# Normalised tiles in 11 slots, five ahead, and the first group's sums copied by ScalarE

## The chip, the cores and the metric

The kernel runs on the 8 cores of one Trainium2 chip. Each core computes one batch element, without talking to the others. The metric is the device time of the slowest core in microseconds.

## What is computed

A layer of pre-normalised linear attention and a feed-forward part whose inputs and weight are quantised in blocks of 32:

```python
def _L0_attn_ref(x, W_qkv, W_proj, b_proj):
    qkv = (x @ W_qkv.T).reshape(B, N, 3, h, d).transpose(2, 0, 3, 1, 4)
    q, k, v = (qkv[0], qkv[1], qkv[2])
    q = jnp.exp(-0.5 * jnp.square(q))
    k = jnp.exp(-0.5 * jnp.square(k))
    kv = jnp.einsum('bhnd,bhne->bhde', k, v)
    k_sum = k.sum(axis=2)
    z = 1.0 / (jnp.einsum('bhnd,bhd->bhn', q, k_sum) + 1e-06)
    out = jnp.einsum('bhnd,bhde,bhn->bhne', q, kv, z)
    return out.transpose(0, 2, 1, 3).reshape(B, N, C) @ W_proj.T + b_proj

def _L0_ffn_ref(x, weight, bias):
    xd = (xq * xs[..., None]).reshape(x2.shape)   # _mx_quantize, blocks of 32
    wd = (wq * ws[..., None]).reshape(w2.shape)
    return xd @ wd.T + bias

x = x + _L0_attn_ref(_layernorm(x), W_qkv, W_proj, b_proj)
x = x + _L0_ffn_ref(_layernorm(x), weight, bias)
```

The input is 8 x 4096 x 1024 in float32, with 16 heads of 64; one core has 4096 tokens.

## The kernel before

The 4096 tokens are 32 tiles of 128. Each engine's program is written out by hand, in the order in which it runs; semaphores join them. The work has two halves.

**First half: statistics over all tokens.** Instead of v, the kernel sums G = k^T · LN(x) over all tokens, and multiplies by W_v once at the end. The tiles are taken in six groups that begin at `STARTS = (0, 4, 10, 16, 22, 27, NT)`. For each group there is a *k phase* and a *g phase*:

- VectorE computes mean and variance of a tile (`stats1`, lines 630 to 633) and normalises it to bf16 in a slot of `ring` (`norm1`, line 640). `ln_step(n)` is `norm1(n)` and then `stats1(n + 2)`. ScalarE makes the reciprocal root between the two (`rstd1`, lines 826 and 828).
- SP has the normalised tile transposed by DMA into `lnT` (line 306), and then loads the x tile four further on (line 285). Tiles 0 to 3 are transposed by TensorE instead.
- k phase: for each tile TensorE computes k in two halves, 8 matmuls each (`k_unit`, line 394). ScalarE squares and takes the exponential into `kts` slots (`k_half`, lines 839 and 844), GpSimd adds the result to the sum of k (`k_accumulate`, line 962).
- g phase: 16 units, one for each half h and each chunk c of 128 channels (`g_unit`, line 406); a unit has one matmul for each tile of the group and reads the normalised slots. VectorE takes each unit out of PSUM (`g_evict`): a copy for group 0 (line 654), an addition to `gt` for the others (line 656), and to bf16 for the last (line 660). Six PSUM banks are used in turn; TensorE waits for a bank's eviction before it writes it again (`bank_free`).

A normalised slot is free when its group's g phase is over. With `LNS = 9` slots `norm1(n)` waits for the group of tile n - 9, and `kts` slots lie behind them.

Between these steps VectorE quantises the feed-forward weight, a block row of 128 at a time: `quant_w(j)`, j from 0 to 7, five operations (lines 664 to 672). SP transposes each one into `wd` (`wd_transpose(j)`, line 297) and loads the next (`wf_load`, line 293).

In the last group the weights of the second half are loaded by GpSimd's queue: `wq` (line 975) after the accumulation of tile 25 and when all eight transposes of `wd` have landed, since it overwrites their staging; `wp` (line 980) after that of tile 28 and when all 32 tiles are normalised, since it overwrites the x tiles; `wv` (line 969) when k is done. The g phase of the last group has the first q tiles between its units.

**Second half: per tile.** q (line 455), projection (line 484) and feed-forward (line 499), 16 matmuls each, on a TensorE that is nearly always busy; the other engines normalise, quantise and add. Slots of `ring` hold the biases, q and transposed tiles there (`bp_bc`, `bf_bc`, `qtm`, `qT`, `xdT`).

Of the kernel before, what the change touches and what calls it, by code (L numbers as in the profile page):

```python
# [7 lines left out]
F32 = mybir.dt.float32  # L8
# [3 lines left out]
AF = mybir.ActivationFunctionType  # L12
# [6 lines left out]
FIRST = 4  # L19
STARTS = (0, 4, 10, 16, 22, 27, NT)  # L20
NG = len(STARTS) - 1
LNS = 9
KS = 6


def build_nc():
# [47 lines left out]
    def slot(i, n=1):  # L74
        return ring[:, i * D:(i + n) * D]

    bp_bc, bf_bc = slot(0, 2).bitcast(F32), slot(2, 2).bitcast(F32)
    wpv = xa[:].bitcast(BF16)
    kvT = ksr[:]
    qk = kacc[:]  # L80
# [105 lines left out]
    def gts(u):  # L186
        return gt[:, 512 * u:512 * (u + 1)]
# [10 lines left out]
        return wq[:, (4 + j % 2) * D:(5 + j % 2) * D]  # L198

    def qtm(n):  # L200
        return slot(5 + n % 4)

    def qT(n):
        return slot((14, 15, 16, 9)[n % 4])

    def xdT(n):
        return slot(10 + n % 3)

    def l2s(n):
        return xa[:, (n % 2) * D:(n % 2 + 1) * D]  # L210
# [72 lines left out]
    def sync_program(e):  # L283
# [6 lines left out]
        def wf_load(j):  # L290
            if j >= 2:
                e.wait_ge(wfq, j - 1)
            e.dma_start(out=l2w(j), in_=wf_d[128 * j:128 * (j + 1), :]).then_inc(wf_s[j % 2], 16)

        def wd_transpose(j):
            e.wait_ge(wfq, j + 1)
            e.dma_start_transpose(
                out=wd[:].rearrange("p (c o) -> p c o", c=8)[:, :, 128 * j:128 * (j + 1)],
                in_=xdw(j)).then_inc(wtr[j % 2], 16)
# [3 lines left out]
        for n in range(NT):  # L303
            e.wait_ge(nrm, n + 1)
            if n >= FIRST:
                e.dma_start_transpose(out=chunks(lnt(n)), in_=lns(n)).then_inc(ltr[n % 4], 16)  # L306
            if n + 4 < NT:
                load1(n + 4)
            if n == 4:
                wf_load(0)  # L310
                wf_load(1)
            for g in range(1, 5):
                if n == (STARTS[g] + 4 if g > 1 else STARTS[2]):
                    wd_transpose(2 * g - 2)
                    if g < 4:
                        wf_load(2 * g)
                if n == STARTS[g + 1]:
                    wd_transpose(2 * g - 1)
                    if g < 4:
                        wf_load(2 * g + 1)  # L320

        def store(n):
            e.dma_start(out=out_d[128 * n:128 * (n + 1), :], in_=xs2(n)).then_inc(sto[n % 8], 16)
# [291 lines left out]
    def vector_program(e):  # L615
# [32 lines left out]
        def g_evict(g, h, c):  # L648
            u = 8 * h + c
            i = unit_no[("g", g, h, c)]  # L650
            p = bank[banks[i]]
            e.wait_ge(gmm, g_count(g, h, c))
            if g == 0:
                e.tensor_copy(gts(u), p).then_inc(gev, 1)
            elif g < NG - 1:
                e.tensor_tensor(gts(u), p, gts(u), ALU.add).then_inc(gev, 1)
            else:
                if u in (1, 3, 5, 9):
                    e.drain()
                e.tensor_tensor(gtb(u), p, gts(u), ALU.add).then_inc(gev, 1)  # L660
# [25 lines left out]
        stats1(3)  # L686
        norm1(2)
        norm1(3)
        for c in range(8):
            g_evict(0, 0, c)  # L690
        stats1(4)
        stats1(5)
        ln_step(4)
        for c in range(8):
            g_evict(0, 1, c)
            if c == 1:
                ln_step(5)
            if c == 5:
                ln_step(6)
        for g in range(1, NG):  # L700
            s, end = STARTS[g], STARTS[g + 1]
            for n in range(s + 3, end):
                ln_step(n)
                if 1 < g < NG - 1 and n == s + 3:
                    quant_w(2 * g - 2)
            if g == 1:
                quant_w(0)
            if g == NG - 1:
                break
            quant_w(2 * g - 1)  # L710
            for h in range(2):
                for c in range(8):
                    g_evict(g, h, c)
                    if 8 * h + c in (3, 7, 11):
                        ln_step(end + (8 * h + c) // 4)

        den = tr[:, 192:256].bitcast(F32)

# [103 lines left out]
    def scalar_program(e):  # L822
# [23 lines left out]
        def q_exp(u):  # L846
# [5 lines left out]
                e.wait_ge(qtr[n % 4], 16 * (n // 4))  # L852
            e.activation(qtm(n)[:, 512 * h:512 * (h + 1)], sqs(u), AF.Exp, scale=-0.5).then_inc(qex, 1)  # L853

        def norm2(n):
            q = n % 4
            e.wait_ge(rs1, n + 1)
            e.activation(nm[:, q:q + 1], rsum[:, q:q + 1], AF.Copy, bias=0.0, scale=-1.0 / D)  # L858
            e.drain()
            if n >= 2:  # L860
                e.wait_ge(xq, n - 1)
            e.activation(l2s(n), xs2(n), AF.Square, bias=nm[:, q:q + 1], accum_out=ssq[:, q:q + 1])
            e.drain()
            e.activation(lv[:, q:q + 1], ssq[:, q:q + 1], AF.Ln, bias=eps5[:], scale=1.0 / D)
            e.drain()
            e.activation(rstd[:, q:q + 1], lv[:, q:q + 1], AF.Exp, scale=-0.5)
            e.drain()
            e.activation(nb[:, q:q + 1], nm[:, q:q + 1], AF.Identity, scale=rstd[:, q:q + 1])
            e.drain()
            e.activation(l2s(n), xs2(n), AF.Identity, bias=nb[:, q:q + 1],  # L870
                         scale=rstd[:, q:q + 1]).then_inc(nr2, 1)
# [9 lines left out]
        evict_ln(3)  # L881
        for n in range(FIRST):
            k_half(0, n)
        k_half(1, 0)
        k_half(1, 1)
        rstd1(4)
        k_half(1, 2)
        k_half(1, 3)
        rstd1(5)
        rstd1(6)  # L890
        rstd1(7)
        rstd1(8)
        for g in range(1, NG):
            s, end = STARTS[g], STARTS[g + 1]
            for n in range(s, end):
                k_half(0, n)
                k_half(1, n)
                if n == s and n + 5 < NT:
                    rstd1(n + 5)
                if s + 2 <= n < end - 2 and n + 4 < NT:  # L900
                    rstd1(n + 4)
            if g < NG - 1:
                for n in range(end + 2, min(end + 5, NT)):
                    rstd1(n)

        def merge_evict(c):
            e.wait_ge(mcm, c + 1)
# [38 lines left out]
    def gpsimd_program(e):  # L946
# [17 lines left out]
        for n in range(NT):  # L964
            if n == NT - 1:

                e.wait_ge(kmm, 2 * NT)
                for h in range(2):
                    e.dma_start(out=wa[:, 4096 * h:4096 * (h + 1)], in_=wv_d[:, h, :]).then_inc(wv_s[h], 16)
            k_accumulate(n)  # L970
            if n == STARTS[NG - 1] - 2:
                e.wait_ge(wtr[0], 64)
                e.wait_ge(wtr[1], 64)
                for i in range(4):
                    e.dma_start(out=wq[:, 2048 * i:2048 * (i + 1)].rearrange("p (c o) -> p c o", c=2),
                                in_=wq_d[:, 2 * i:2 * i + 2, :]).then_inc(wq_s[i], 16)
            if n == NT - 4:
                e.wait_ge(nrm, NT)
                for i in range(4):
                    e.dma_start(out=wpv[:, 2048 * i:2048 * (i + 1)].rearrange("p (c o) -> p c o", c=2),  # L980
                                in_=wp_d[:, 2 * i:2 * i + 2, :]).then_inc(wp_s[i], 16)
# [82 lines left out]
```

## Time and profile before

| | |
|---|---|
| median of 3 runs | 638.93 us (636.66 to 638.96) |
| profiled execution | 643.52 us |
| its span on the slowest core, core 3 | 642.0 us |
| spans of all cores | 631.0, 618.5, 618.8, 642.0, 617.3, 631.7, 616.0, 621.4 us |
| TensorE busy, core 3 | 578.7 us (90%) |
| VectorE busy, core 3 | 495.5 us (77%) |
| ScalarE busy, GpSimd busy | 289.7 us (45%), 297.6 us (46%) |

A span goes from a core's first to its last instruction. The profile is of one execution, and of its slowest core unless another is named. In its rows, PE is TensorE, DVE VectorE, ACT ScalarE, POOL GpSimd and SP SyncE; L394 is line 394 of the kernel. A row of a timeline gives the start in us, the duration in us, and what ran (output<-inputs, shape, how many in a row); in brackets stands how long the engine was idle before and what ended that. Rows of matmuls that follow each other overlap by a little, so starts are the ones to subtract. "DMA lnT<-ring" is the landing of a transposed tile.

### The profile page before, as it was taken

The numbers are of one execution on the slowest core, as the hardware profiler recorded it, in microseconds if no ns is written. First come the engines' busy times: TensorE is split into PE (matmuls) and PEld (weight loads), VectorE is DVE, ScalarE is ACT, GpSimd is POOL, SyncE is SP. The second block draws the span as 40 slices with busy tenths as digits, with TensorE's granted clock in tenths as the row PEclk, the third lists the DMA queues.
The fourth block names the chain that finished last, engine by engine and source line by source line (L and its number), as shares of the span: only waits on it lengthen the run. The fifth ranks groups of instructions, "written<-read, shape, count | busy, mean of one in ns | idle before, by whom it ended". The sixth has DMA issues, their size and how long they took to land.

```text
span 642.0 us, 9340 instructions; the slowest of 8 cores (616.0 to 642.0 us)
## 1 busy us (share of the span) xinstructions
PE 578.7 (90%) x2704; PEld 261.6 (41%) x2704; DVE 495.5 (77%) x660; ACT 289.7 (45%) x561; POOL 297.6 (46%) x153
## 2 busy tenths in 40 slices
PE   2999996996999923799999999999999999999886
PEld 1444442442444411345444444444444444444333
DVE  5299989599598900047699999999998999999975
ACT  3447235135135121322674655646464555546452
POOL 2045314216105231202776575756656575756563
PEclk9999998999999976799999999999999999999999
DMA  8759196286193599667335565554656465555434
GB/s 201 192 129 231 30 255 130 80 196 149 20 200 93 115 133 122 30 125 185 111 117 137 145 179 132 165 150 147 165 144 180 127 172 132 164 136 161 98 82 164
DMA packets 120961, 90.26 MB, mean 141 GB/s; under 512 B 105424, under 2 KB 105424, under 8 KB 120656
## 3 DMA queue, kind: packets, MB, share of 16 engines
q1 hardware_dynamic: 118464, 79.71, 50.8%
q0 software_dynamic: 2448, 9.96, 9.2%
q8 instruction: 23, 0.38, 0.3%
q14 instruction: 26, 0.21, 0.1%
HBM read 55.57 MB, written 16.78 MB: 113 GB/s over the span
## 4 chain that ended last, share of the span: by engine, by line
PE 70%; DMA 12%; DVE 6%; DVEq 4%; SPq 3%; issue 2%; ACTq 1%; ACT 1%; POOL 0%; POOLq 0%
PE mm L455 17%; PE att L484 16%; PE ffp L499 15%; DMA lnT<-ring 8%; PE att L406 5%; PE ffp L406 4%; DVEq L632 4%; PE mm L406 3%; PE mm L394 3%; DMA wa<-wk 2%; PE ffp L394 2%; PE att L394 1%; SPq L306 1%; ACTq L840 1%; DMA ring<-xa 1%
## 5 line engine op out<-in xcount | busy, mean ns | idle before, releaser
L962 POOL TENSOR_TENSOR kacc<-kacc,ring 128x1024 f32<-128x1024 f32 x30 | 68.2, 2275 | 147.8 <-ACT ring L844 147.6
L993 POOL TENSOR_TENSOR ring<-ring,zr 128x1024 bf16<-128x1024 bf16 x32 | 60.8, 1901 | 125.8 <-DVE zr L734 125.8
L484 PE MATMUL att<-wa,ring 128*128 128x512 bf16 x512 | 115.7, 379 | 1.7 <-DVE gt L771 1.6
L455 PE MATMUL mm<-wq_sb,lnT 128*128 128x512 bf16 x512 | 116.4, 379 | 0.0
L499 PE MATMUL ffp<-wd_sb,ring 128*128 128x512 bf16 x464 | 106.6, 383 | 2.3 <-DMA ring<-xa 2.3
L985 POOL TENSOR_TENSOR gt<-gt,ring 128x1024 f32<-128x1024 f32 x32 | 75.4, 2359 | 8.7 <-DMA ring<-bffn 8.7
L989 POOL TENSOR_TENSOR gt<-gt,ring 128x1024 f32<-128x1024 f32 x32 | 75.5, 2359 | 4.1 <-ACT xa L870 4.1
L484 PEld LDWEIGHTS att<-wa,ring 128*128 128x128 bf16 x512 | 49.9, 98 | 62.6 <-issue 2.6
L455 PEld LDWEIGHTS mm<-wq_sb,lnT 128*128 128x128 bf16 x512 | 50.0, 98 | 60.2
L499 PEld LDWEIGHTS ffp<-wd_sb,ring 128*128 128x128 bf16 x464 | 45.7, 99 | 58.7 <-issue 5.4
L394 PE MATMUL mm<-wa,lnT 128*128 128x512 bf16 x192 | 47.3, 401 | 18.3 <-DMA lnT<-ring 17.8
L394 PE MATMUL ffp<-wa,lnT 128*128 128x512 bf16 x160 | 41.5, 418 | 20.4 <-DMA lnT<-ring 19.8
L858 ACT ACTIVATE nm<-rsum 128x1 f32<-128x1 f32 x32 | 6.5, 203 | 117.3 <-DVE gt L771 117.3
L771 DVE SCALAR_TENSOR_TENSOR gt<-att,gt 128x1024 f32<-128x1024 f32 x32 | 39.1, 1222 | 11.4 <-PE att L484 11.3
L406 PE MATMUL att<-ring 128*128 128x512 bf16 x198 | 46.0, 379 | 0.9 <-ACT ring L844 0.9
L826 ACT ACTIVATE lv<-mv,eps 128x1 f32<-128x1 f32 x32 | 9.3, 290 | 81.4 <-DVE mv L633 81.4
L853 ACT ACTIVATE ring<-sqb 128x512 bf16<-128x512 f32 x64 | 40.3, 630 | 8.3
L849 ACT ACTIVATE sqb<-mm 128x512 f32<-128x512 f32 x64 | 37.1, 580 | 13.2 <-PE mm L455 13.2
L730 DVE TENSOR_REDUCE tr<-kacc 128x16 f32<-128x1024 f32 x32 | 39.3, 1228 | 4.6 <-issue 0.5
L844 ACT ACTIVATE ring<-sqb 128x512 bf16<-128x512 f32 x64 | 40.3, 630 | 5.5
L726 DVE TENSOR_TENSOR kacc<-ring,kvp 128x1024 f32<-128x1024 bf16 x32 | 39.1, 1220 | 2.9
L870 ACT ACTIVATE xa<-gt,nb,rstd 128x1024 f32<-128x1024 f32 x32 | 39.7, 1241 | 2.4 <-issue 0.3
(103 smaller groups left out, 797.1 us busy)
## 6 DMA issues: line engine op xcount, KB each, us to landing
gt<-x SPq DMA_DIRECT2D x32, 512.0 KB, 4.1
out<-gt SPq DMA_DIRECT2D x31, 512.0 KB, 2.9
xa<-x SPq DMA_DIRECT2D x29, 512.0 KB, 5.3
wq_sb<-wf SPq DMA_DIRECT2D x8, 512.0 KB, 6.2
wa<-wk POOLq DMA_DIRECT2D x4, 512.0 KB, 14.1
wq_sb<-wq POOLq DMA_DIRECT2D x4, 512.0 KB, 12.2
xa<-wp POOLq DMA_DIRECT2D x4, 512.0 KB, 25.7
wa<-wv POOLq DMA_DIRECT2D x2, 1024.0 KB, 10.9
```

What stands on the lines that cost most here:

```text
L394: m = e.matmul(bank[banks[i]], lnT_tile(c, n), w_half(wa, c, h), start=(c == 0), stop=(c == 7))
L406: m = e.matmul(bank[banks[i]], lns(n)[:, 128 * c:128 * (c + 1)], kts(n)[:, 512 * h:512 * (h + 1)], start=(n == first), stop=(n == end - 1))
L455: m = e.matmul(mm[h], lnT_tile(c, n), w_cols(wq, c, 512 * h), start=(c == 0), stop=(c == 7))
L484: m = e.matmul(bank[2 + g], qT(n)[:, 128 * c:128 * (c + 1)], w_half(wa, c, g), start=(c == 0), stop=(c == 7))
L499: m = e.matmul(bank[4 + g], xdT(n)[:, 128 * c:128 * (c + 1)], w_cols(wd, c, 512 * g), start=(c == 0), stop=(c == 7))
L844: e.activation(kts(n)[:, 512 * h:512 * (h + 1)], sqs(k), AF.Exp, scale=-0.5).then_inc(kex, 1)
L853: e.activation(qtm(n)[:, 512 * h:512 * (h + 1)], sqs(u), AF.Exp, scale=-0.5).then_inc(qex, 1)
L870: e.activation(l2s(n), xs2(n), AF.Identity, bias=nb[:, q:q + 1], scale=rstd[:, q:q + 1]).then_inc(nr2, 1)
L962: e.tensor_tensor(ksr[:] if n == NT - 1 else kacc[:], kacc[:], kts(n), ALU.add).then_inc(kac, 1)
L985: e.tensor_tensor(xs2(n), xs2(n), bp_bc, ALU.add).then_inc(xb, 1)
L989: e.tensor_tensor(xs2(n), xs2(n), bf_bc, ALU.add).then_inc(xf, 1)
L993: e.tensor_tensor(heads(qtm(n)), heads(qtm(n)), zs(n).broadcast_to([128, 16, 64]), ALU.mult).then_inc(qzd, 1)
```

## The change

The normalised tiles get 11 slots instead of 9, with the `kts` slots behind them, and the tiles of the second half move to other slots. Tiles are normalised five ahead of the group's end instead of three. In each group the two quantisations now both come before the g phase's evictions, with one step between them, in group 4 too. SP's transposes of the weight blocks stand in pairs behind tile s + 7. The copies of group 0's sums move from VectorE to ScalarE, with the roots of tiles 4, 5, 7 and 8 between them. GpSimd issues the `wp` loads after tile 26 instead of tile 28.

```diff
-LNS = 9
-KS = 6
+LNS = 11
+AHEAD = 5
...
-    bp_bc, bf_bc = slot(0, 2).bitcast(F32), slot(2, 2).bitcast(F32)
+    bp_bc, bf_bc = slot(5, 2).bitcast(F32), slot(7, 2).bitcast(F32)
...
-        return slot(5 + n % 4)
+        return slot(n % 4)
...
-        return slot((14, 15, 16, 9)[n % 4])
+        return slot((4, 10, 16, 13)[n % 4])
...
-        return slot(10 + n % 3)
+        return slot((9, 11, 12)[n % 3])
...
# sync_program
-            if n == 4:
+            if n == 7:
                 wf_load(0)
                 wf_load(1)
-            for g in range(1, 5):
-                if n == (STARTS[g] + 4 if g > 1 else STARTS[2]):
-                    wd_transpose(2 * g - 2)
-                    if g < 4:
-                        wf_load(2 * g)
-                if n == STARTS[g + 1]:
-                    wd_transpose(2 * g - 1)
-                    if g < 4:
-                        wf_load(2 * g + 1)
+            for g in range(1, NG - 1):
+                if n == STARTS[g] + AHEAD + 2:
+                    for j in range(2 * g - 2, 2 * g):
+                        wd_transpose(j)
+                        if j + 2 < 8:
+                            wf_load(j + 2)
...
# vector_program
-        for c in range(8):
-            g_evict(0, 0, c)
         stats1(4)
         stats1(5)
-        ln_step(4)
-        for c in range(8):
-            g_evict(0, 1, c)
-            if c == 1:
-                ln_step(5)
-            if c == 5:
-                ln_step(6)
-        for g in range(1, NG):
+        for n in range(4, 8):
+            ln_step(n)
+        done = 8
+        for g in range(1, NG - 1):
             s, end = STARTS[g], STARTS[g + 1]
-            for n in range(s + 3, end):
-                ln_step(n)
-                if 1 < g < NG - 1 and n == s + 3:
-                    quant_w(2 * g - 2)
-            if g == 1:
-                quant_w(0)
-            if g == NG - 1:
-                break
+            while done < s + AHEAD + 2:
+                ln_step(done)
+                done += 1
+            quant_w(2 * g - 2)
+            ln_step(done)
+            done += 1
             quant_w(2 * g - 1)
             for h in range(2):
                 for c in range(8):
                     g_evict(g, h, c)
-                    if 8 * h + c in (3, 7, 11):
-                        ln_step(end + (8 * h + c) // 4)
+                    if 8 * h + c in (3, 7, 11) and done < min(end + AHEAD, NT):
+                        ln_step(done)
+                        done += 1
...
# scalar_program
+        def first_sum(h, c):
+            e.wait_ge(gmm, g_count(0, h, c))
+            e.activation(gts(8 * h + c), bank[banks[unit_no[("g", 0, h, c)]]], AF.Copy,
+                         bias=0.0).then_inc(gev, 1)
...
+        for c in range(8):
+            first_sum(0, c)
+            if c in (1, 4):
+                rstd1(4 + c // 4)
         k_half(1, 0)
         k_half(1, 1)
-        rstd1(4)
+        rstd1(6)
         k_half(1, 2)
         k_half(1, 3)
-        rstd1(5)
-        rstd1(6)
-        rstd1(7)
-        rstd1(8)
+        for c in range(8):
+            first_sum(1, c)
+            if c in (1, 4):
+                rstd1(7 + c // 4)
+        done = 9
...
-                if n == s and n + 5 < NT:
-                    rstd1(n + 5)
-                if s + 2 <= n < end - 2 and n + 4 < NT:
-                    rstd1(n + 4)
-            if g < NG - 1:
-                for n in range(end + 2, min(end + 5, NT)):
-                    rstd1(n)
+                late = end + AHEAD + 2 if n == end - 1 else s + AHEAD + (2, 3, 4)[min(n - s, 2)]
+                while done < min(late, NT):
+                    rstd1(done)
+                    done += 1
...
# gpsimd_program
-            if n == NT - 4:
+            if n == STARTS[NG - 1] - 1:
                 e.wait_ge(nrm, NT)
```

In the changed program L306 and L297 keep their numbers, L962 is L960, L975 is L973 and L980 is L979.

GpSimd's order where the weights of the second half are issued; wa, wq_sb and xa are the places of wv, wq and wp, and a wait for nrm is one for normalised tiles. Before:

```order
L962 TENSOR_TENSOR kacc<-kacc,ring 128x1024 [waits kex,kac] x25
L975 DMA wq_sb<-wq 128x2048 [waits wtr0,wtr1]
L975 DMA wq_sb<-wq 128x2048 x3
L962 TENSOR_TENSOR kacc<-kacc,ring 128x1024 [waits kex,kac] x3
L980 DMA xa<-wp 128x2048 [waits nrm]
L980 DMA xa<-wp 128x2048 x3
```

Now:

```order
L960 TENSOR_TENSOR kacc<-kacc,ring 128x1024 [waits kex,kac] x25
L973 DMA wq_sb<-wq 128x2048 [waits wtr0,wtr1]
L973 DMA wq_sb<-wq 128x2048 x3
L960 TENSOR_TENSOR kacc<-kacc,ring 128x1024 [waits kex,kac]
L979 DMA xa<-wp 128x2048 [waits nrm]
L979 DMA xa<-wp 128x2048 x3
```

One accumulation lies between the two sets of loads, where three lay.

SP's order at the end of the first half, from tile 26 on; L306 transposes a normalised tile, L297 a block of the weight (the last two, j = 6 and 7), and wfq is the count of quantised blocks. Before:

```order
L306 DMA_TRANSPOSE lnT<-ring 128x8x128 [waits nrm]
L285 DMA xa<-x 128x1024
L297 DMA_TRANSPOSE wd_sb<-wq_sb 128x8x128 [waits wfq]
L306 DMA_TRANSPOSE lnT<-ring 128x8x128 [waits nrm]
L285 DMA xa<-x 128x1024
L297 DMA_TRANSPOSE wd_sb<-wq_sb 128x8x128 [waits wfq]
L306 DMA_TRANSPOSE lnT<-ring 128x8x128 [waits nrm] x4
```

Now:

```order
L306 DMA_TRANSPOSE lnT<-ring 128x8x128 [waits nrm]
L285 DMA xa<-x 128x1024
L306 DMA_TRANSPOSE lnT<-ring 128x8x128 [waits nrm]
L285 DMA xa<-x 128x1024
L306 DMA_TRANSPOSE lnT<-ring 128x8x128 [waits nrm] x2
L297 DMA_TRANSPOSE wd_sb<-wq_sb 128x8x128 [waits wfq] x2
L306 DMA_TRANSPOSE lnT<-ring 128x8x128 [waits nrm] x2
```

The last weight block was transposed behind tile 27, with four tiles to come; now it stands behind tile 29, and tiles 30 and 31 are the only ones after it.

## Rows read from the trace of the kernel before

**Rows 1.** The page's head, and TensorE's busy tenths in 40 slices.

```profile
span 642.0 us, 9340 instructions; the slowest of 8 cores (616.0 to 642.0 us)
PE   2999996996999923799999999999999999999886
```

**Rows 2.** Timeline of TensorE, core 3: where k and g phases begin, and two waits.

```profile
88.05 3.62 PE L394 MATMUL att<-wa,lnT 128*128 128x512 bf16 x16
...
116.71 2.75 PE L406 MATMUL att<-ring 128*128 128x512 bf16 x12
...
137.43 3.62 PE L394 MATMUL mm<-wa,lnT 128*128 128x512 bf16 x16
...
165.13 2.75 PE L406 MATMUL mm<-ring 128*128 128x512 bf16 x12
...
185.85 3.62 PE L394 MATMUL ffp<-wa,lnT 128*128 128x512 bf16 x16
...
204.78 2.32 PE L406 MATMUL att<-ring 128*128 128x512 bf16 x10
...
222.05 3.62 PE L394 MATMUL mm<-wa,lnT 128*128 128x512 bf16 x16
...
241.04 5.81 PE L394 MATMUL ffp<-wa,lnT 128*128 128x512 bf16 x16 [11.92 <-DMA lnT<-ring]
261.06 6.04 PE L394 MATMUL mm<-wa,lnT 128*128 128x512 bf16 x16 [14.21 <-DMA lnT<-ring]
...
270.39 2.32 PE L406 MATMUL att<-ring 128*128 128x512 bf16 x10
```

**Rows 3.** Timeline of TensorE, core 1: the k phase of group 5.

```profile
core 1 of [0, 1, 2, 3, 4, 5, 6, 7], span 618.5 us
...
222.68 3.62 PE L394 MATMUL mm<-wa,lnT 128*128 128x512 bf16 x16
...
247.98 2.32 PE L406 MATMUL att<-ring 128*128 128x512 bf16 x10
```

**Rows 4.** DMA queues of core 1, 222 to 232 us: packets, MB, share.

```profile
q0 software_dynamic: 456, 1.67, 99.6%
q1 hardware_dynamic: 284, 0.07, 6.1%
```

**Rows 5.** The page's count of DMA packets, core 3, whole span.

```profile
DMA packets 120961, 90.26 MB, mean 141 GB/s; under 512 B 105424, under 2 KB 105424, under 8 KB 120656
```

**Rows 6.** DMA issues and landings: L306 on core 3, L306 at 220.6 on core 1, L975, L980.

```profile
DMA to landing us min/median/max: 3.0/3.7/36.2
...
DMA to landing us min/median/max: 14.4/14.4/14.4
...
L975 POOL DMA_DIRECT2D wq_sb<-wq x4: 535/560/615, 218.9 to 220.6; - x4
...
DMA to landing us min/median/max: 7.4/12.2/15.8
...
L980 POOL DMA_DIRECT2D xa<-wp x4: 547/562/575, 232.8 to 234.4; - x4
...
DMA to landing us min/median/max: 22.6/25.7/29.0
```

**Rows 7.** The page's groups: ScalarE squares q out of PSUM.

```profile
L849 ACT ACTIVATE sqb<-mm 128x512 f32<-128x512 f32 x64 | 37.1, 580 | 13.2 <-PE mm L455 13.2
```

**Rows 8.** Timeline of VectorE, core 3: a quantisation's ends, a step, two evictions.

```profile
199.22 1.22 DVE L664 TENSOR_REDUCE small<-wq_sb 128x32 f32<-128x1024 f32 x1
...
202.85 2.87 DVE L672 TENSOR_TENSOR wq_sb<-y,small 128x1024 bf16<-128x1024 fp8e4 x1 [0.43 <-issue]
...
214.55 0.81 DVE L640 TENSOR_SCALAR ring<-xa,mv,rstd 128x1024 bf16<-128x1024 f32 x1
...
216.75 1.26 DVE L656 TENSOR_TENSOR gt<-ffp,gt 128x512 f32<-128x512 f32 x2
```

**Rows 9.** Timeline of SP: the last transpose of a weight block is issued.

```profile
212.77 1.22 SPq L297 DMA_TRANSPOSE wd_sb<-wq_sb  x1
```

More of the change, by code:

```diff
@@ L652, in g_evict @@
             e.wait_ge(gmm, g_count(g, h, c))
-            if g == 0:
-                e.tensor_copy(gts(u), p).then_inc(gev, 1)
-            elif g < NG - 1:
+            if g < NG - 1:
                 e.tensor_tensor(gts(u), p, gts(u), ALU.add).then_inc(gev, 1)
```

## The prediction

> **What bounds the kernel now.** I read the head of the page first [rows 1]: the spans of the cores run from 616 to 642 us, and the time is that of the slowest, core 3. Its profiled execution took 643.52 us, 1.5 more than the span; that is 4.6 us above the median of the three runs, 638.93, so my sum is made against 642.0 and 643.52, not against the median.
>
> The page's row of slices [rows 1] shows TensorE busy from end to end in the second half of the span, and the holes, down to 2 and 3 tenths, in the first half. What a change can win lies there, so I went to TensorE's timeline [rows 2]. The first half alternates: a k phase (line 394, 16 matmuls per token tile) and a g phase (line 406, 16 units of one matmul per tile of the group). The g phase of group 4 runs from 204.78 to 222.05, 17.27 us for 80 matmuls, or 0.216 us each. So a tile of the k phase should take 16 x 0.216 = 3.45 us, six tiles 20.7 and five 17.3. They take more: group 2 from 88.05 to 116.71 is 28.7 (8.0 lost), group 3 from 137.43 to 165.13 is 27.7 (7.0 lost), group 4 from 185.85 to 204.78 is 18.9 (1.7 lost), and group 5 from 222.05 to 270.39 is 48.3 (31.1 lost). Sum: 47.8 us. Every long wait there ends with a DMA that writes lnT: the transposed tile is late.
>
> The cores differ in the last group alone. Core 1 takes 25.3 us for the same k phase, 222.68 to 247.98 [rows 3], and loses 8.0 where core 3 loses 31.1; the difference of 23.1 is nearly the whole of 642.0 - 618.5. So there are two costs: late normalisation in groups 2 to 4, and, in group 5, transposes that are slow to land.
>
> Why they are slow is in the DMA view of core 1 while the wq loads run [rows 4]: in 10 us the queue of the loads (q0) moved 456 packets and the queue of the transposes (q1) 284, 3.67 KB against 0.25 KB each. Both have work, and they take turns about packet by packet, so a transpose gets one small packet for each large one. The page counts 105,424 small packets [rows 5]; the program has 98 transposes (28 of tiles in the first half, 8 of the feed-forward weight, 32 of q, 30 of the second normalisation), so one is about 1,076 packets. At 456 turns in 10 us it needs 23.6 us beside a load and 3 to 4 us alone. The landings say the same [rows 6]: transposes of line 306 take 3.7 us in the median, 36.2 at most; the one that core 1 issued just behind the wq loads took 14.4, as long as the last of those loads needed.
>
> **The change, part by part.**
>
> ScalarE takes the 16 copies of group 0. One costs 0.58 us there by the nearest row [rows 7], a squaring of the same shape out of PSUM. TensorE makes a sum in 4 x 0.216 = 0.86 us, so ScalarE keeps up: 8 copies and two reciprocal roots are under 6.9 us. It takes them when it had nothing to do, and the squares behind it start no later. What can go wrong: the root for tile 4 stands between copies 2 and 3 and waits for the statistics of a tile just loaded; if it is late, the PSUM banks are, and TensorE stands. The nearest row for that is far, the 8.0 that group 2 lost to late tiles. On the other side VectorE, rid of the copies, normalises tiles 4 to 8 early, which can only help group 1, by no more than those 8.0. I take nothing, since the copies fit.
>
> Groups 1 to 4: with 11 slots, tiles up to five past the group have their slot before the group's sums end, and the code normalises them in the previous g phase. Tiles s to s+4 are ready when the k phase begins, and tile s+5 is the first thing that VectorE does in it: needed 17.3 us later, landed after 1 + 3.7. All waits of groups 2 to 4 go: 8.0 + 7.0 + 1.7 = 16.7 us. What covers this is that VectorE keeps up. It has three steps of 2.2 us, 214.55 to 216.75, and two quantisations of 6.5, 199.22 to 205.72 [rows 8] in a k phase, 19.6 us against 20.7, and then 16 sums of 0.63 and three steps in a g phase, 16.7 against 20.7. It begins on the sums a little late, and six PSUM banks (7.8 us of TensorE) absorb that.
>
> Group 5. Let G be the start of the g phase of group 4. Before, the second quantisation ended at 205.72, 19.9 us after the k phase began, with two steps ahead of it; now there are three, so 22.1, and as the k phase takes 17.3, that is G + 4.8. The last weight transpose is issued then, and no longer behind tile 27. Before, 6.1 us lay between its issue at 212.77 [rows 9] and the first wq load at 218.9 [rows 6]; so wq is now issued at G + 10.9. Tile 30 is normalised after four sums, G + 4.8 + 2.5 + 0.8 = G + 8.1: it lands at about G + 12, just ahead of the loads' first packets, and is needed at G + 27.6. Tile 31 follows at G + 11.4, after the loads were issued. POOL now runs one accumulation between wq and wp instead of three and asks for the same 32 tiles, so wp is issued at about G + 15, long before wq has landed (15.8 us [rows 6]): q0 has no pause until about G + 40. Tile 31 has to crawl: 23.6 us and the 3 of an unhindered landing, G + 38. It is needed at G + 17.3 + 13.8 = G + 31.1. That leaves a wait of 7, and the 16 matmuls behind the wait took 6.04 instead of 3.62 [rows 2], 2.4 more: 9.5, say 10 us in place of core 3's 31.1.
>
> The Trainium skill, "DMA: Bandwidth & Descriptors", section "Queues, rings and completion order", states that a DMA engine changes between queues only after a whole packet, typically of 9 to 17 descriptors. If each of the 1,076 records were one descriptor, a turn would carry 9 of them or more and tile 31 would land in time; the sum would be the one of the second case below. The trace shows fewer than one for each large packet, and I go by that.
>
> Bounds of this term: nothing, if tile 31 gets through ahead of the loads; at most about 27, if tiles 30 and 31 both crawl on a core where wq and wp take as long as on core 3. There wp was issued at 232.8 and took 29.0 to land, so 44 us from the first wq load: G + 55, less 31.1, and 2.4.
>
> Lines of the other slots (the broadcast biases, q and its transposes) only move inside the ring; each new slot is free at the point where the old one was, so they cost nothing. The second half is TensorE's and stays.
>
> **Sum**: 642.0 - 47.8 + 10 = 604.2 for core 3. The slowest of eight cores will not be the average one; I add 1.3. With the 1.5 around the span: 607 us, 36.5 below the profiled execution and 32 below the median.
>
> **The rivals.**
>
> Tile 31 is on time. For it: VectorE has been faster in some quantisations, and 1 or 2 us decide whether it is issued before the loads. Against: it waits for eight sums, the loads for none. Time: 642.0 - 47.8 + 1.5 = 596. Chance 0.15.
>
> Both last tiles crawl. For it: tile 30 has but 1 or 2 us before the first load packets, and the loads now follow each other, while before a pause between wq and wp let three tiles through. On an ordinary core two tiles are through once q0 is empty, at G + 42: 13 us lost, time 609; on a core like core 3, 27 lost, time 622. Something from 612 to 627 has chance 0.24.
>
> The lead is not kept. ScalarE computes the roots between its squares, and waits for statistics; if VectorE falls behind by a step, the waits of groups 2 to 4 stay and only the last group gains. Time: 643.5 less 4 to 12, about 635. Against it: the loads of VectorE above. Chance 0.05; with a gain within 0.5%, 0.03 more.
>
> Slower than before: VectorE's sums come too late for the PSUM banks. Both quantisations now stand in front of the group's 16 sums, without exception, and GpSimd's accumulations run beside them. From a delay of 7.8 us after the g phase begins, each microsecond more is lost in each of four groups. To undo the gain of some 37 us it would take 9 us per group, that is three steps and two quantisations of about 37 us instead of 19.6: time 645. Chance 0.03.
>
> **The numbers.** A measurement of this kernel tells 0.5%, about 3.2 us, from no change. My forecast, 600 to 612 with 607 the likeliest, has chance 0.50. The range of 597 to 622 takes in most of the first two rivals: outside remain the very early tile 31, the worst crawl, and the last two cases, together 0.2. Faster by over 0.5%: 0.50 + 0.15 + 0.24 + 0.05 = 0.94; within 0.5%: 0.03; slower: 0.03.
>
> **What would show it.** Right: k phases of groups 1 to 3 at 20.7 us and of group 4 at 17.3; no wait for lnT before group 5; there one wait, for tile 31 alone, of some 7 us on every core, that ends while wp is still moving; the g phase of group 4 with no wait for a sum. Wrong in its first half: waits for lnT or for VectorE's sums in groups 2 to 4. Wrong in its second: a wait for tile 30, or none, or one that ends only with wp. And the forecast fails altogether if some core shows again a loss of 20 us or more in group 5.

## The result and the profile after

The changed kernel takes 608.53 us in the median of four runs (607.91 to 609.2), against 637.79 us for the kernel before (four runs, 633.29 to 638.96). The ratio is 0.9554, with an interval of 0.9504 to 0.9604: 29 us, or 4.5%, faster. Medians and ratios, here and below, are taken over the executions in which neither half of the chip's cores lags at a lower granted clock and which lie within 1.5% of the kernel's fastest. The profiled execution took 608.57 us. The page's head and its row of TensorE's tenths answer to [rows 1].

```profile
span 607.0 us, 9338 instructions; the slowest of 8 cores (601.6 to 607.0 us)
PE   1999999999999968999999999999999999999876
```

One hole is left, in slices 15 and 16 of 40, about 212 to 243 us, and the cores now lie within 5.4 us of each other, where 26 lay between them. The timeline of TensorE on the slowest core, 6, shows the hole. It is to be read like [rows 2], with line 392 for the k phase and line 404 for the g phase: the first row is the start of the g phase of group 4, G.

```profile
190.61 2.32 PE L404 MATMUL att<-ring 128*128 128x512 bf16 x10
...
207.88 3.62 PE L392 MATMUL mm<-wa,lnT 128*128 128x512 bf16 x16
211.33 3.62 PE L392 MATMUL att<-wa,lnT 128*128 128x512 bf16 x16
214.78 3.62 PE L392 MATMUL ffp<-wa,lnT 128*128 128x512 bf16 x16
218.24 3.62 PE L392 MATMUL mm<-wa,lnT 128*128 128x512 bf16 x16
229.26 5.13 PE L392 MATMUL att<-wa,lnT 128*128 128x512 bf16 x16 [7.41 <-DMA lnT<-ring]
234.23 2.32 PE L404 MATMUL att<-ring 128*128 128x512 bf16 x10
```

Tiles 27 to 30 run without a wait; tile 31 comes 7.41 us late, and the k phase takes 234.23 - 207.88 = 26.35 us instead of 17.27. The core of the prediction's sum, core 3, loses the same way, and this row stands against the 31.1 us that [rows 2] showed there.

```profile
228.38 6.48 PE L392 MATMUL att<-wa,lnT 128*128 128x512 bf16 x16 [6.64 <-DMA lnT<-ring]
234.69 2.32 PE L404 MATMUL att<-ring 128*128 128x512 bf16 x10
```

The other hole is a small one in the g phase of group 1, 0.6 to 1.1 us on four cores and 0.2 or none on the others: a unit waits for VectorE to take its sum out of PSUM. Core 6:

```profile
77.52 2.75 PE L404 MATMUL ffp<-ring 128*128 128x512 bf16 x12 [0.63 <-DVE gt L652]
```

The same differences of starts, taken on all eight cores, give the lengths of the phases (lowest to highest core, in us; K is a k phase, G a g phase; G of groups 2 to 4 is 20.7, 20.7 and 17.3 in every kernel of this study). Without a wait K1 to K3 and G1 would be 20.7, K4 and K5 17.3.

| kernel | K1 | G1 | K2 | K3 | K4 | K5 |
|---|---|---|---|---|---|---|
| before | 21.2-25.1 | 20.7 | 27.5-28.7 | 25.2-28.8 | 18.8-19.0 | 22.8-48.3 |
| after | 20.7 | 21.0-22.0 | 20.7 | 20.7 | 17.3 | 24.8-27.2 |

On core 3 groups 2 to 4 give 16.6 us, group 5 gives 31.1 - 9.7 = 21.4, group 1 gives 0.6 in its k phase and takes 1.2 in its g phase: 37.4. The span fell by 642.0 - 605.2 = 36.8.

**Why tile 31 is late** stands in three views of core 6. SP issues the transposes of tiles 30 and 31 (line 306) at 197.3 and 203.1; the first lands in 3.2 us, the second in 25.8. GpSimd issues wq (line 973) from 198.1 and wp (line 979) from 203.6:

```profile
L306 SPq DMA_TRANSPOSE lnT<-ring x2: 1232/1360/1489, 197.3 to 203.1; - x2
...
DMA to landing us min/median/max: 3.2/14.5/25.8
...
L973 POOL DMA_DIRECT2D wq_sb<-wq x4: 547/562/572, 198.1 to 199.7; - x4
...
DMA to landing us min/median/max: 7.8/12.6/17.1
...
L979 POOL DMA_DIRECT2D xa<-wp x4: 547/561/573, 203.6 to 205.2; - x4
...
DMA to landing us min/median/max: 16.5/20.1/23.6
```

The last piece of wp lands at 205.2 + 23.6 = 228.8, tile 31 at 203.1 + 25.8 = 228.9; on every core tile 31 lands 0.1 to 0.3 us after the last of wp. The DMA view of core 6 (packets, MB, share of the queue of the loads, q0, and of the transposes, q1, as in [rows 4]) in six stretches: 203 to 208, 208 to 213, 213 to 218, 218 to 223, 223 to 227, 227 to 229.

```profile
q0 software_dynamic: 201, 0.76, 101.7%
...
q0 software_dynamic: 208, 0.73, 93.4%
q1 hardware_dynamic: 199, 0.05, 7.3%
...
q0 software_dynamic: 215, 0.81, 95.1%
q1 hardware_dynamic: 219, 0.06, 8.2%
...
q0 software_dynamic: 241, 0.86, 97.7%
q1 hardware_dynamic: 239, 0.06, 8.7%
...
q0 software_dynamic: 198, 0.75, 96.2%
q1 hardware_dynamic: 197, 0.05, 9.3%
...
q0 software_dynamic: 38, 0.09, 22.6%
q1 hardware_dynamic: 202, 0.04, 12.0%
```

For 5 us after the issue none of tile 31's packets moves. Then q1 moves 657 packets of 0.25 KB in 15 us, while q0 moves 664 of 3.6 KB: one for one. It stays so up to 227, with 197 against 198. The last 202 of the 1,056 go through in under 2 us, as q0 runs dry. Equal counts could also come of bursts, several packets of one queue and then as many of the other. The start times of the single packets speak against it: from 213 to 223 us a load packet starts in the 10 ns before the end of a small one 1.5 times for each small packet, where the neighbouring 10 ns have 0.3 to 0.6; another small one starts there 0.5 times, which is no more than around it. So each small packet is followed by a load packet.

**VectorE**, core 6, around G = 190.61: the last operation of the second quantisation, as the last row of one stands in [rows 8], then a normalisation of 0.81 us (tile 30) and one of 2.90 (tile 31).

```profile
192.90 1.23 DVE L668 TENSOR_TENSOR wq_sb<-y,small 128x1024 bf16<-128x1024 fp8e4 x1
194.04 1.28 DVE L652 TENSOR_TENSOR gt<-att,gt 128x512 f32<-128x512 f32 x2
...
196.44 0.81 DVE L638 TENSOR_SCALAR ring<-xa,mv,rstd 128x1024 bf16<-128x1024 f32 x1
...
200.12 2.90 DVE L638 TENSOR_SCALAR ring<-xa,mv,rstd 128x1024 bf16<-128x1024 f32 x1
202.94 1.27 DVE L652 TENSOR_TENSOR gt<-ffp,gt 128x512 f32<-128x512 f32 x2
```

### The profile page after: what moved, and what is told of

Same layout as the page of the kernel before. It is cut to its first block, busy times and chain, and to the rows that moved or that the text cites. A ratio compares the mean times of both kernels' runs of the same rounds, so it can differ in the third digit from the quotient of the medians.

```text
span 607.0 us, 9338 instructions; the slowest of 8 cores (601.6 to 607.0 us)
## 1 busy us (share of the span) xinstructions
PE 572.0 (94%) x2704; PEld 260.9 (43%) x2704; DVE 484.1 (80%) x644; ACT 298.4 (49%) x577; POOL 297.4 (49%) x153
## 4 chain that ended last, share of the span: by engine, by line
PE 81%; DMA 8%; DVE 4%; DVEq 2%; issue 1%; SPq 1%; ACT 1%; ACTq 1%; POOL 0%; POOLq 0%
PE mm L453 18%; PE att L482 17%; PE ffp L497 15%; PE att L404 6%; PE ffp L404 5%; PE mm L392 5%; DMA lnT<-ring 4%; PE att L392 4%; PE mm L404 4%; PE ffp L392 4%; DMA wa<-wk 2%; DMA xa<-x 1%; DVEq L630 1%; DVE y L666 1%; DVE ring L638 1%
## 5 line engine op out<-in xcount | busy, mean ns | idle before, releaser
L482 PE MATMUL att<-wa,ring 128*128 128x512 bf16 x512 | 117.1, 383 | 3.4 <-DMA ring<-ring 3.3
L960 POOL TENSOR_TENSOR kacc<-kacc,ring 128x1024 f32<-128x1024 f32 x30 | 68.1, 2271 | 106.3 <-ACT ring L834 105.7
L497 PE MATMUL ffp<-wd_sb,ring 128*128 128x512 bf16 x464 | 104.9, 379 | 2.3 <-DMA ring<-xa 2.3
L638 DVE TENSOR_SCALAR ring<-xa,mv,rstd 128x1024 bf16<-128x1024 f32 x32 | 40.7, 1270 | 7.6 <-ACT rstd L818 7.3
L392 PE MATMUL mm<-wa,lnT 128*128 128x512 bf16 x192 | 45.4, 390 | 0.9 <-DMA wa<-wk 0.9
L392 PE MATMUL att<-wa,lnT 128*128 128x512 bf16 x160 | 38.2, 392 | 7.6 <-DMA lnT<-ring 7.4
L839 ACT ACTIVATE sqb<-mm 128x512 f32<-128x512 f32 x64 | 37.1, 579 | 13.5 <-PE mm L453 13.5
```

Of the source, the lines that this page charges most:

```text
L392: m = e.matmul(bank[banks[i]], lnT_tile(c, n), w_half(wa, c, h), start=(c == 0), stop=(c == 7))
L482: m = e.matmul(bank[2 + g], qT(n)[:, 128 * c:128 * (c + 1)], w_half(wa, c, g), start=(c == 0), stop=(c == 7))
L497: m = e.matmul(bank[4 + g], xdT(n)[:, 128 * c:128 * (c + 1)], w_cols(wd, c, 512 * g), start=(c == 0), stop=(c == 7))
L638: e.tensor_scalar(lns(n), xs1(n), mv[:, 2 * q:2 * q + 1], rstd[:, q:q + 1], ALU.subtract, ALU.mult).then_inc(nrm, 1)
L960: e.tensor_tensor(ksr[:] if n == NT - 1 else kacc[:], kacc[:], kts(n), ALU.add).then_inc(kac, 1)
```

## The experiments

Three theories were at stake. Where do the last 8 to 10 us of group 5 come from: the crossing with the loads, turn by turn? What gave groups 2 to 4: the lead and its slots, or the order of VectorE's steps? And is the copy on ScalarE worth nothing? Each kernel was compared with the kernel before, on the same chip; its median and ratio are given, and the phases that it moved. The runs were spread over three chips, on which the kernel before took 634.8, 637.2 and 635.4 us, and the changed kernel was not run again beside them: between two kernels a difference of medians and one of ratios can disagree by 2 us, and the lengths of the phases, each from one profiled execution, are the third witness.

### wp issued after tile 28 again (changed kernel)

```diff
-            if n == STARTS[NG - 1] - 1:
+            if n == NT - 4:
```

> The changed kernel with one line undone: GpSimd asks for wp after tile 28 again, not after tile 26. My theory (a transposed tile gets one small packet per load packet, and goes through at once when the load queue is empty): wq has landed some 26 us after the g phase of group 4 begins, wp does not follow before 28, so tile 31 slips through the pause and lands before it is needed at 31.1. The wait of 5 to 8 us for tile 31 and its slow matmuls go: 608.5 - 9 = 599 to 600. Rival (the loads slow everything by their bytes, whatever their order; or tile 31 is late because VectorE is late): the wait stays at 5 us or more, 606 to 609.

599.19 us, ratio 0.9437 (0.9381 to 0.9494). K5 is 17.3 us on every core, with no wait for lnT. On core 6 tile 31 is issued at 202.9, as in the changed kernel, and wp at 218.5:

```profile
L306 SPq DMA_TRANSPOSE lnT<-ring x2: 1233/1506/1778, 197.2 to 202.9; - x2
...
DMA to landing us min/median/max: 3.1/8.4/13.6
...
L979 POOL DMA_DIRECT2D xa<-wp x4: 538/554/575, 218.5 to 220.1; - x4
...
q0 software_dynamic: 106, 0.37, 60.7%
q1 hardware_dynamic: 834, 0.21, 43.4%
```

The last two rows are its DMA queues from 213 to 216: as wq runs out (106 packets), q1 moves 834 in 3 us. So tile 31 needed the pause between the two sets of loads. The move of wp by two tiles, one part of the change, costs 608.53 - 599.19 = 9.3 us by the medians, 1.2% or some 7.5 us by the ratios, and 7.5 to 9.9 us by the cores' K5. No kernel of the study is faster than this one by more than the intervals.

### wq issued when tile 31 has landed (changed kernel)

```diff
                 e.wait_ge(wtr[1], 64)
+                e.wait_ge(ltr[3], ln_moved(NT - 1))
```

> The changed kernel, with wq (and so wp behind it) held back until the transpose of tile 31 has landed. My theory: tile 31, alone on the DMA engines, lands 3 to 4 us after its issue, some 16 us after the g phase of group 4 begins; nothing in group 5 waits for lnT; wq lands at about 31, and its first use is at 36.7 or so: 599 to 600, as in the run with wp after tile 28. Rival: wq comes too late for q, or accumulations queue behind it: a new wait of some us behind the first two sums of group 5, 601 to 606.

599.34 us, ratio 0.9432 (0.9367 to 0.9497), K5 17.3 on every core. Tile 31, with no load beside it, lands 3.0 us after its issue on core 4. The loads begin at 205.6 there, 7.5 us later than in the changed kernel, and that costs nothing; wp is again issued before wq has landed. So it is the crossing and nothing about tile 31 itself.

### The same loads in packets of 1 KB (changed kernel)

```diff
-                    e.dma_start(out=wq[:, 2048 * i:2048 * (i + 1)].rearrange("p (c o) -> p c o", c=2),
-                                in_=wq_d[:, 2 * i:2 * i + 2, :]).then_inc(wq_s[i], 16)
+                    c, o = 4 * (i // 2), 512 * (i % 2)
+                    e.dma_start(out=wq[:].rearrange("p (c o) -> p c o", c=8)[:, c:c + 4, o:o + 512],
+                                in_=wq_d[:, c:c + 4, o:o + 512]).then_inc(wq_s[i], 16)
```

and wp likewise.

> The changed kernel with wq and wp loaded in the same four pieces each, but cut by columns, so that a piece is made of runs of 1 KB in the on-chip memory instead of 4 KB: four times as many packets for the same bytes. Theory A (queues take turns packet by packet): tile 31 gets up to four times as many turns and crosses in some 6 us instead of 20, lands before it is needed, and the wait in group 5 goes, unless the shorter packets make the loads themselves longer: 599 to 602. Theory B (the load queue is served first, or the share goes by bytes): tile 31 lands only when wp has landed, as in the changed kernel, 606 to 612.

599.16 us, ratio 0.9413 (0.934 to 0.9485), K5 17.3 on every core. The moments of issue are as in the changed kernel, wp's too, but tile 31 lands after 13.5 us on core 0 (13.3 to 14.6 on the cores). Its queues from 208 to 213:

```profile
q0 software_dynamic: 627, 0.62, 96.2%
q1 hardware_dynamic: 515, 0.13, 41.1%
```

The loads still move at nearly full share, and tile 31 lands at 217.5, 16 us before the last of wp (206.8 + 27.1 = 233.9). With load packets of a quarter of the size, q1 moved 515 in 5 us instead of 199, again no more than one for each of q0's. Had the shares gone by bytes, q1 would have kept its old pace; it moved two and a half times as much. The turn is a packet, at 1 KB as at 4 KB: that is shown here without any change in when things are issued. The crossing took longer than the 6 us expected, since for 4 us none of its packets moved and the rest took 9. The price is that the last piece of wp took 27.1 us to land, not 23.6.

### wp held until tile 31 has landed (kernel before)

```diff
                 e.wait_ge(nrm, NT)
+                e.wait_ge(ltr[3], ln_moved(NT - 1))
```

> The kernel before, with one wait more: GpSimd asks for wp only when the transpose of tile 31 has landed. My theory: cores 0, 3 and 5 lost 18 to 31 us in group 5 because wp was issued while tiles 29 to 31 were still on their way; with wp held back every core loses what the others lost, 5.5 to 8, and the slowest core takes about 621 to 623 instead of 638. Rival (these cores are slow for another reason, for instance the memory they share): 635 to 638, with losses of 15 us and more in group 5 on some core.

625.71 us, ratio 0.9858 (0.9789 to 0.9926). K5 is 23.1 to 27.3 us; no core takes 35 or 48 any more. On core 3, the one of the 31.1:

```profile
240.27 6.13 PE L394 MATMUL ffp<-wa,lnT 128*128 128x512 bf16 x16 [7.33 <-DMA lnT<-ring]
246.25 3.62 PE L394 MATMUL mm<-wa,lnT 128*128 128x512 bf16 x16
```

Core 3 now loses 10.0 us in group 5. So of its 31.1 us of loss about 21 came from transposes that met wp, and the rest is tile 29, which still crosses wq. The time is some 4 us above what was expected, because the slowest core is now one that loses in groups 1 to 3 (K1 up to 26.2, K2 up to 28.6), of which the expectation, built from core 3, took no account.

### A lead of three (changed kernel)

```diff
-AHEAD = 5
+AHEAD = 3
...
                         done += 1
+        while done < NT:
+            ln_step(done)
+            done += 1
```

The added loop normalises tiles 30 and 31 behind the sums of group 4, where the shorter lead leaves them.

> The changed kernel with a lead of 3 tiles instead of 5 (11 slots, both quantisations before the sums, ScalarE's copies, wp after tile 26 all kept; tiles 30 and 31 are normalised after group 4's sums). Theory A (the lead is what pays): tile s+5 is normalised behind one quantisation and lands 17 us into the k phase at the earliest, so groups 2 and 3 lose several us each, and in group 5 tiles 30 and 31 both meet the weight loads: 615 to 625. Theory B (the order pays: no quantisation stands between tile s+4 and its step): tile s+5 lands just in time, groups 2 to 4 lose under 2 us each, and only group 5 is worse, by 2 to 6: 610 to 616.

627.75 us, ratio 0.9855 (0.9799 to 0.9912): both numbers missed. The median and the ratio rest on four of twelve executions (623.9 to 631.6); seven others took 628.2 to 640.3 and one 688.7, so the gain may be smaller than the ratio says. But the phases tell the theories apart. K2 is 21.6 to 22.0, K3 21.6 and K4 17.3: with the lead of the kernel before, groups 2 and 3 keep their gain but for 0.9 to 1.3 us each, and group 4 the whole of it. K1 is 21.6 to 28.0, which neither theory had, and K5 26.1 to 41.0, worse than either said: tiles 29 to 31 are all issued after wq, and cross wq and wp. Two waits of core 3:

```profile
69.44 5.30 PE L392 MATMUL att<-wa,lnT 128*128 128x512 bf16 x16 [4.20 <-DMA lnT<-ring]
...
245.94 6.36 PE L392 MATMUL mm<-wa,lnT 128*128 128x512 bf16 x16 [13.82 <-DMA lnT<-ring]
```

### A lead of three, wp held until tile 31 has landed

The edit above, and the wait of the fourth experiment before wp.

> The run with a lead of 3, and wp besides held back until the transpose of tile 31 has landed. The run with a lead of 3 lost 0.9 us in each of groups 2 and 3, 0.9 to 7 in group 1, and 9 to 24 in group 5. If the loss in group 5 is the crossing of tiles 30 and 31 with the weight loads, it falls to 0 to 4 us (both are through once wq is, 26 us after the g phase of group 4 begins, and are needed at 27.6 and 31.1); what stays is group 1 and 2 x 0.9: 601 to 608. Rival (tiles 30 and 31 are late because VectorE normalises them only after group 4's sums): 6 us and more in group 5, 609 to 615.

607.42 us, ratio 0.9549 (0.9501 to 0.9597). K5 is 17.3 to 19.4, so nearly all that the shorter lead lost in group 5 was the crossing with wp. K1 stays at 21.6 to 27.9 (K2 and K3 at 21.6 to 22.3). Against the kernel of the first experiment (0.9437) the lead of five is worth about 1.1%, 7 us, and it earns most of them in group 1.

### 11 slots in the kernel before, nothing else

```diff
-LNS = 9
+LNS = 11
```

and the new places of `bp_bc`, `bf_bc`, `qtm`, `qT` and `xdT` with it.

> The kernel before with 11 slots and the changed places in the second half, and nothing else: the order of every engine is as before. Theory A (the order is what made the tiles late: they were normalised only when the program came to them): no change, 632 to 640, and the same waits of 7 to 8 us in groups 2 and 3. Theory B (a step waited for its slot): waits in groups 2 to 4 shrink, 620 to 630.

636.1 us, ratio 0.9979 (0.9933 to 1.0025). K2 26.7 to 28.7, K3 26.0 to 28.6, K4 18.7 to 19.6: the waits of the kernel before. No slot was missing there. What is left is the order of the instructions, in which quantisations stood ahead of steps that TensorE needed in the same k phase. The new order with nine slots was not run.

### VectorE's copies and ScalarE's old roots in the changed kernel

```diff
-            if g < NG - 1:
+            if g == 0:
+                e.tensor_copy(gts(u), p).then_inc(gev, 1)
+            elif g < NG - 1:
```

with the kernel before's order of `ln_step(4)` to `ln_step(6)` between the copies, and its roots of tiles 4 to 8.

> The changed kernel with the 16 copies of group 0 back on VectorE (and the roots of tiles 4 to 8 where they were). My theory: TensorE's g phase of group 0 takes the same; tiles 4 and 5 are normalised 8 us later and land just when they are needed, so group 1 loses 0.5 to 4.5 us by core, as before, and all later groups nothing: 609 to 613. Rival (VectorE has no time left in groups 1 to 4 and passes the delay on): waits of several us in groups 2 to 4 too, 615 or more. Other rival (ScalarE's copies are worth nothing): 608 to 609.

614.44 us, ratio 0.9676 (0.9618 to 0.9734): slower than the changed kernel by 5.9 us by the medians, 7.7 by the ratios, and 1.4 us above the range expected. Nearly all of it lies in group 1: K1 is 22.9 to 25.9 and G1 22.6 to 24.8, together 5.2 to 7.2 us lost by core, where the changed kernel loses 0.3 to 1.2. K2 to K4 stay at their floor, so VectorE does not pass the delay on. The loss in G1 was not expected. Core 4:

```profile
61.06 0.29 ACT L826 ACTIVATE lv<-mv,eps 128x1 f32<-128x1 f32 x1 [3.52 <-DVE mv L631]
...
61.16 3.61 PE L392 MATMUL ffp<-wa,lnT 128*128 128x512 bf16 x16 [0.98 <-DMA lnT<-ring]
67.61 3.61 PE L392 MATMUL mm<-wa,lnT 128*128 128x512 bf16 x16 [2.85 <-DMA lnT<-ring]
...
77.10 1.67 PE L404 MATMUL ffp<-ring 128*128 128x512 bf16 x7 [1.34 <-ACT ring L844]
...
85.31 2.75 PE L404 MATMUL ffp<-ring 128*128 128x512 bf16 x11 [1.36 <-DVE gt L654]
```

The first row is ScalarE at a root: it stood for 3.52 us until VectorE had the tile's statistics, with the squares and exponentials of the k phase behind it, and the first wait of the g phase, at 77.10, is for such an exponential (line 844). The second, at 85.31, is for VectorE's sum. The edit takes back the copies and the places of the roots together; how the loss divides between them was not tried.

### ScalarE's copies alone, in the kernel before

The same part turned round: `first_sum`, its roots, and VectorE's steps of tiles 4 to 6 without copies between them.

> The kernel before with ScalarE's copies of group 0 alone. In the changed kernel taking them back cost 5.9 us, 3 to 5 in the k phase of group 1 and 1 to 3 in its g phase. In the kernel before, group 1 lost 0.6 to 4.4 us in its k phase and nothing in its g phase, and the last group's losses vary by core by 20. Theory: group 1's waits go, everything behind it stays: 1 to 4 us less than before, hardly to be told in the time, plain in the k phase of group 1 (20.7 on each core). Rival: group 2 takes the gain back, since its waits are VectorE's and not group 1's.

636.2 us, ratio 0.9996 (0.995 to 1.0041). K1 is 20.7 on every core, instead of 21.2 to 25.1, but the time doesn't move: the slowest core is set by its group 5, 24.1 to 50.9 us in the profiled execution, which at 647.5 us was a long one. Group 2 does not take the gain back: K2 is 27.5 in the mean of the cores, against 28.0 before.

### wp after tile 28, and the root of tile 9 early (changed kernel)

```diff
+        rstd1(9)
-        done = 9
+        done = 10
```

on top of the first experiment's edit.

> The run with wp after tile 28, and besides ScalarE computes the root of tile 9 right behind the last copy of group 0, not behind the first k tile of group 1. My theory: in group 1 VectorE stood waiting for that root and came some 3 us late to the group's sums, for which TensorE waited 0 to 2 us by core; with the root early these go: 597.5 to 599, against 599.2. Rival (VectorE is late there for another reason, the two quantisations): no difference, 599.

599.86 us, ratio 0.9411 (0.9375 to 0.9448), the same as the first experiment's 0.9437 (0.9381 to 0.9494). G1 is 20.7 to 23.0, where it was 20.7 to 22.9. It is at 20.8 or less on five cores, where it was on one, but the core that loses most, core 2, waits as long as there. So the root of tile 9 isn't what holds VectorE's sums on the cores that set the time. What remains are the two quantisations ahead of the sums; that is argued from the order and was not tried.

## Why the prediction was right, and where its terms were off

**Groups 2 to 4** went as forecast: K2, K3 and K4 at their floor on all cores, 16.6 us on core 3, where 16.7 were forecast. The reason was named only in part. The prediction spoke of 11 slots and of tiles that are ready when the k phase begins; the slots alone give nothing (ratio 0.9979), and a lead of three with the new order, also in 11 slots, keeps each within 1.6 us of its floor. It is the order of the steps before the quantisations that pays there; whether nine slots would do for it is open.

**Group 5** came out as one wait, for tile 31 alone, 5.4 to 7.7 us by core, and with the slow matmuls behind it 7.5 to 9.9; 10 was forecast, and core 3 has 9.7. The moments, from G on core 6: the quantisation ended at G + 3.5 (forecast 4.8), wq was issued at G + 7.5 (10.9), tile 30 at G + 6.7 (8.1) and landed in 3.2 us, tile 31 was issued at G + 12.5 (11.4), wp at G + 13 (15). Tile 31 landed at G + 38.3 (38). The single figures were each off by 1 to 3 us and partly cancelled: the loads were 3.4 us early, since the quantisation ended 1.3 early and 3.9 us lay between the last weight transpose and wq, not 6.1; tile 31 was 1.1 late, since its normalisation took 2.90 us and not 0.81. That the landing came out within 0.3 us is in part luck.

The landing itself was forecast as 23.6 us of turns and 3 more. Measured are 5 us in which none of its packets moved, then 44 turns per us one for one, which for its 1,056 packets would need 24 us, and a last stretch that went faster because q0 thinned out from G + 36.4 and was through at G + 38 (40 was forecast). The first 5 us stood in the prediction's own rows and were not seen: in [rows 4] all 284 packets of the transpose fall into the last 7 of the 10 us, beside 291 of the loads. Core 1, 225 to 232 us:

```profile
q0 software_dynamic: 291, 1.06, 97.1%
q1 hardware_dynamic: 284, 0.07, 8.7%
```

The "fewer than one for each large packet" that the prediction read there is this pause; once it is over, the turns are one for one.

So one sign of "what would show it" was missed: the wait did not end while wp was moving, but with it, to 0.1 us, and the prediction had called a wait "that ends only with wp" a sign against its second half. The mechanism stands all the same, by the packets of 1 KB, where the tile landed 16 us ahead of wp: in the changed kernel the loads were through a little too early, and at the pace of the turns the tile's last 202 packets would have taken 4 us more.

The Trainium skill, "DMA: Bandwidth & Descriptors", section "Queues, rings and completion order", has an engine change queues after a packet of typically 9 to 17 descriptors. If a small record is one descriptor, tile 31 would have landed in time; 657 of its packets against 664 of the loads say one record a turn, and that decides it here. A record of the loads is one contiguous run, of 4 KB or of 1 KB as they are cut; no run shows whether that is what the page calls a descriptor.

**The copies on ScalarE** were counted at nothing, "since the copies fit". They do fit, at 0.58 to 0.60 us a copy, but the term was mis-sized: with the new places of the roots they are worth some 6 us in the changed kernel. What they bring is not their own time but VectorE's, which has tiles 4 to 8 done earlier, and ScalarE's, which stands shorter at a root ahead of its squares (on core 4, from 50 to 70 us, for 1.9 us at most instead of 4.0). The prediction allowed for a gain of up to 8.0 in group 1 and took none of it, because core 3, from which the sum was made, had lost just 0.6 us there, while core 5 had lost 4.4. "The cores differ in the last group alone" was not so: K1 ran from 21.2 to 25.1 and K3 from 25.2 to 28.8. For the changed kernel's own total this changes little: on core 3 the sum said 604.2 and the span is 605.2. It matters for what each part is worth.

**The g phase of group 1** loses 0.3 to 1.2 us to late sums, where the prediction took the PSUM banks to absorb it. This is the one place where the mechanism of the slower rival shows, in one group of four and with at most 1.2 of the 9 us per group that it would have needed.

**The slowest core** was put 1.3 us above the sum; it is 2.8 above (607.0); the time around the span, forecast as 1.5, is 1.6. Total 607.0 forecast, 608.53 measured.

**Where gain was left.** Six kernels show the two parts side by side, as ratios to the kernel before:

| | wp meets the last transposes | it doesn't |
|---|---|---|
| order of before | 1 | 0.9858 |
| changed order, lead of three | 0.9855 (four of twelve executions) | 0.9549 |
| changed order, lead of five | 0.9554 | 0.9437 |

The lead of five brings tiles out of the way of the loads; the changed place of wp puts one back. Without it the kernel stands at 599.2 us.

## What to carry to other kernels

A transpose by DMA was 1,056 small packets here, and beside a bulk load it got one for each large one. Let loads that nobody awaits start when the last transpose has landed, or cut them in runs of 1 KB; here either was worth 7.5 to 9.9 us of 608, by core, and the late start cost nothing. More buffers without another order of the instructions did nothing here; and a stage that delays a few of eight cores hides what every other edit is worth, so read all cores before calling a part worthless.

## What was not expected of the hardware

A transpose issued while the loads were moving moved no packet for 5 us on core 6 of the changed kernel (201 load packets from 203 to 208 us, none of the transpose), and none for 4 us with load packets of 1 KB (core 0, issued at 204.0, none up to 208). On the cores its first packet moved 3.8 to 5.0 us after the issue in the changed kernel, leaving out core 0, where tile 30 was still on its way, and 4.1 to 6.2 us with packets of 1 KB. In the run in which wq was held back, with no load beside it, it moved after 1.1 to 1.2 us, and the tile landed in 3.0. So the extra pause, some 3 to 5 us, does not shrink with the loads' packets. What the transpose waits for was not tried.

VectorE's normalisation of a tile took 0.81 us at 196.44 on core 6 and 2.90 at 200.12, where an accumulation of GpSimd (2.17 us) began at 200.29. The pair is no accident. Of the first half's 256 normalisations on the eight cores of the changed kernel, the 176 with no accumulation beside them took 0.79 to 0.82 us, and the 80 that overlapped one took 2.6 in the median and up to 2.9. The Trainium skill, "SBUF — State Buffer", section "Who interferes with whom", describes such an exclusion between the two engines, and lets the one that issued first go on. These rows agree with the exclusion; the order at 200.12 is not as the page has it, since VectorE's record begins 0.17 us ahead of GpSimd's and is yet the long one. No run here took the accumulation away.
